# A table stage without gathers: every table row multiplied with every token

**Trace summary.** How to read it: one execution, slowest core, us unless ns; L and a number is a source line. 1 busy time by engine, 2 the same in 40 slices (tenths; PEclk the granted TensorE clock), 3 DMA queues, 4 the chain that set the end, 5 groups by cost and what they waited for, 6 DMA issues and landing times. The chain is left out here.

```text
span 3721.0 us, 39849 instructions
## 1 busy us (share of the span) xinstructions
PE 2554.3 (69%) x13803; PEld 1647.4 (44%) x13803; DVE 1784.5 (48%) x4647; ACT 970.6 (26%) x1991; POOL 902.1 (24%) x859
## 2 busy tenths in 40 slices
PE   6787499787767357167735547777777665888666
PEld 4534388354344146024413235565555543475222
DVE  4634000475465312337464754555545364233887
ACT  0223122103313112020412323333333332242323
POOL 1100100310000510610000036666666500000342
PEclk9987699799978678588965878878877877856767
DMA  6300244230211255340010051111112100000000
GB/s 153 110 8 19 103 177 161 73 57 17 52 33 30 72 162 170 93 89 4 23 56 0 0 134 50 50 51 47 49 46 55 34 23 0 23 0 0 0 0 23
DMA packets 116663, 209.29 MB, mean 56 GB/s; under 512 B 38439, under 2 KB 67879, under 8 KB 112912
## 3 DMA queue, kind: packets, MB, share of 16 engines
q1 hardware_dynamic: 63344, 102.69, 10.2%
q0 software_dynamic: 53152, 104.45, 9.6%
HBM read 240.40 MB, written 49.09 MB: 78 GB/s over the span
## 5 line engine op out<-in xcount | busy, mean ns | idle before, releaser
L2668 POOL DMA_INDIRECT L2f_G<-in_L2f_table,L2f_idx x512 | 524.8, 1025 | 323.1 <-issue 148.3
L2725 PE MATMUL psum<-L2f_G,L2f_diag 128*128 128x256 f32 x1024 | 319.7, 466 | 194.7 <-issue 109.2
L2725 PEld LDWEIGHTS psum<-L2f_G,L2f_diag 128*128 128x128 f32 x1024 | 234.9, 235 | 277.5 <-issue 142.2
L2903 DVE CUSTOM_DVE_ANT_0 L2f_junk<-L2f_G,L2f_X 128x256 bf16<-128x256 f32 x512 | 186.5, 422 | 43.8 <-issue 20.7
L2795 ACT ACTIVATE L2f_diag<-const,L2f_actd 128x128 f32<-128x128 f32 x528 | 161.3, 389 | 56.9 <-DVE L2f_actd L2917 27.2
L1624 PE MATMUL psum<-L3f_h,weights 128*128 128x512 f32 x128 | 102.3, 952 | 72.4 <-DVE L3f_h L1673 72.4
L989 PE MATMUL psum<-constb 128*128 128x256 bf16 x512 | 81.3, 283 | 95.3 <-ACT L2a_PT L1152 24.6
L2702 PE MATMUL psum<-xT,L2f_mw 128*128 128x256 f32 x512 | 123.3, 385 | 0.0
L2358 POOL DMA_INDIRECT slots_x<-L1f_rows,L1f_put x64 | 61.7, 964 | 249.6 <-ACT L1f_rows L2400 230.3
L2922 DVE TENSOR_TENSOR L2f_acc<-psum,xT 128x256 f32<-128x256 f32 x16 | 6.8, 425 | 227.8 <-PE psum L2732 131.6
L1468 PE MATMUL psum<-L0f_xeT,L0f_we 128*128 128x256 f32 x480 | 108.7, 386 | 0.9 <-DVE L0f_xeT L1503 0.9
(11 more groups left out here) (668 smaller groups left out, 5529.9 us busy)
## 6 DMA issues: line engine op xcount, KB each, us to landing
L1f_we<-in_L1f_w SPq DMA_DIRECT2D x32, 384.0 KB, 3.5
slots_x<-zeros POOLq DMA_DIRECT2D x16, 512.0 KB, 11.6
L1f_xe<-slots_x SPq DMA_DIRECT2D x32, 256.0 KB, 3.8
slots_y<-L1f_ye SPq DMA_DIRECT2D x32, 256.0 KB, 2.3
L2f_G<-in_L2f_table,L2f_idx POOLq DMA_INDIRECT x512
L2x_wb<-in_L2x_w SPq DMA_DIRECT2D x1, 4096.0 KB, 12.1
L0f_xe<-slots_x SPq DMA_DIRECT2D x15, 256.0 KB, 8.8
slots_y<-L0f_ye SPq DMA_DIRECT2D x15, 256.0 KB, 9.1
```

Of the source, the lines that this page charges most:

```text
L2668: nc.gpsimd.indirect_dma_start(out=G[:, h, k, :], out_offset=None, in_=ins["L2f_table"], in_offset=bass.IndirectOffsetOnAxis(ap=IDX[:, t, ...
L2725: mm = nc.tensor.matmul(ps[:, MIX_BANK + t % 2, 0:D], diag[:, i % 2, k, :], row[:, D:2 * D], start=(h == 0 and k == 0), stop=(h == HEADS - ...
L2903: e = V.tensor_tensor_reduce(out=junk[:, k, :], in0=row[:, 0:D], in1=X[:, t % 3, :], scale=1.0, scalar=0.0, op0=ALU.mult, op1=ALU.add, acc ...
```

**Old kernel.**

| what | value |
|---|---|
| time, median of 3 runs | 3717.32 us (3715.6 to 3724.05) |
| the profiled execution, its own time | 3723.21 us |
| span of its trace | 3721.0 us |
| TensorE busy over the span | 2554.3 us (69%) |
| VectorE / ScalarE / GpSimd busy | 1784.5 / 970.6 / 902.1 us |
| the table stage: first TensorE work to the first work of the norm behind it | 2162.9 to 2976.9 us |
| gathers of the stage (issue on GpSimd) | 512, 524.8 us busy |
| TensorE on the picks | 319.7 us busy, 194.7 us idle ahead of them |

**Reference program.**

```python
def _L2_ffn_ref(hidden_states, Wq, keys, down_embed, up_embed, Wg, Wu, Wd):
    ...
    q = jnp.transpose(q, (2, 0, 1, 3, 4))
    sim = jnp.einsum('pbthn,hkpn->pbthk', q, keys)
    sx, ix = jax.lax.top_k(sim[0], TOPK)
    sy, iy = jax.lax.top_k(sim[1], TOPK)
    all_scores = (sx[..., :, None] + sy[..., None, :]).reshape(b, t, HEADS, TOPK * TOPK)
    all_indices = (ix[..., :, None] * NUM_KEYS + iy[..., None, :]).reshape(b, t, HEADS, TOPK * TOPK)
    scores, pk = jax.lax.top_k(all_scores, TOPK)
    indices = jnp.take_along_axis(all_indices, pk, axis=-1)
    down = down_embed[indices]
    up = up_embed[indices]
    w = jnp.einsum('btd,bthkd->bthk', hidden_states, down)
    w = jax.nn.silu(w) * jax.nn.softmax(scores, axis=-1)
    experts_states = jnp.einsum('bthk,bthkd->btd', w, up)
    mlp = jax.nn.silu(hidden_states @ Wg.T) * (hidden_states @ Wu.T) @ Wd.T
    return mlp + experts_states
```

**Modification.** The stage now handles four chunks of 512 tokens. The 4096 table rows are 32 blocks of 128 rows (128 keys each). TensorE multiplies every block's down rows with all tokens of the chunk (`dot`), ScalarE writes silu of that to `W` (expert, token). VectorE turns the picks so that the 32 picks of a token lie on 32 partitions, and writes two sets of one-hots in bulk: `hot` (pick x 128 keys) and `A` (pick x 32 blocks, scaled by the softmax weight). Their product, one per token on 32 of the 128 contraction rows, gives the weight of every table row for that token (`mass`); VectorE multiplies `W` with it (`weigh`), and TensorE multiplies `W` with all up rows (`up`), accumulating in the same two banks as the dense part's `down`. The up products of a chunk alternate with the dot products of the next one. The table and the dense weights come by plain DMAs from the sync queue, the table once more for each chunk; GpSimd has no work in the stage. Best keys and pairs are found as before; the sum of each chunk is added to `xT` in place and normalised there. `landed` waits for a table block's DMA; `query` and `similar` are the products of before, the queries over 512 columns.

```diff
+    ROWS = 32
+    FT = 8
+    TILES = CH // P
+    HT = TILES * HEADS
     PICKS = HEADS * TOPK
+    UNITS = 2 * TILES
+    HALF = 16
+    BLOCKS = ROWS // 2
+    RING, HOT = 3, 3
+    OUT_BANK, DOT_BANK, MASS_BANK, QUERY_BANK, SIM_BANK = 0, 2, 4, 4, 6
+    SIM_AT = ({1: 0, 9: 1, 17: 2, 25: 3}, {3: 0, 8: 1, 13: 2, 18: 3})
+    EXP_AT = (31, 27)
...
+        W = sb("W", [P, ROWS, CH])
+        hot = sb("hot", [P, HOT, HALF, KEYS])
+        A = sb("A", [P, 2, 2 * HALF, ROWS])
+        table = sb("table", [P, RING, 2, 2 * D])
...
+        fw = c.tail["L3a"][:, 0:2 * 3 * D].rearrange("p (k n) -> p k n", k=2)
+        def mass_view(u):
+            t, half = divmod(u, 2)
+            seen = W[:, :, t * P:(t + 1) * P].rearrange("p x (i c) -> p i c x", i=4)
+            return seen[:, :, half * HALF:(half + 1) * HALF, :]
...
-                            nc.gpsimd.indirect_dma_start(
-                                out=G[:, h, k, :], out_offset=None, in_=ins["L2f_table"],
...
+                def dense(m):
+                    if m >= 2:
+                        sp.wait_ge(s["pk_down"].sem, s["pk_down"].at(m - 1))
+                    sp.dma_start(fw[:, m % 2, :], ins["L2f_mlp"][:, m % FT, :]).then_inc(s[mlp[m % 2]].sem, 16)
...
+                def dot(n, x):
+                    row = landed(n, x) if n == 0 else table[:, (n * BLOCKS + x // 2) % RING, x % 2, :]
+                    g = n * ROWS + x
+                    if x == 0 and n:
+                        pe.wait_ge(s["pk_hid"].sem, s["pk_hid"].at(n * FT))
+                    if x >= 2:
+                        pe.wait_ge(s["pk_act"].sem, s["pk_act"].at(g - 1))
+                    for j in range(DH):
+                        mm = nc.tensor.matmul(ps[:, DOT_BANK + x % 2, :], row[:, j * P:(j + 1) * P], c.xT[:, j, cols(n)],
+                                              start=(j == 0), stop=(j == DH - 1))
+                    mm.then_inc(s["pk_dot"].sem, 1)
...
+                def up(n, x):
+                    row = landed(n + 1, x)
+                    if x == 0:
+                        pe.wait_ge(s["pk_weigh"].sem, s["pk_weigh"].at((n + 1) * UNITS))
+                    for o_ in range(DH):
+                        mm = nc.tensor.matmul(ps[:, OUT_BANK + o_, :], row[:, D + o_ * P:D + (o_ + 1) * P], W[:, x, :],
+                                              start=False, stop=(x == ROWS - 1))
...
+                def mass(n, u):
+                    g, t, half = n * UNITS + u, u // 2, u % 2
+                    T_ = n * TILES + t
+                    pe.wait_ge(s["pk_hot"].sem, s["pk_hot"].at(g + 1))
+                    pe.wait_ge(s["pk_picked"].sem, s["pk_picked"].at(T_ + 1))
+                    if g:
+                        pe.wait_ge(s["pk_weigh"].sem, s["pk_weigh"].at(g))
+                    for k in range(HALF):
+                        for i in range(4):
+                            rows = slice(32 * i, 32 * i + 32)
+                            mm = nc.tensor.matmul(ps[:, MASS_BANK + i, k * ROWS:(k + 1) * ROWS], hot[rows, g % HOT, k, :],
+                                                  A[rows, T_ % 2, half * HALF + k, :], start=True, stop=True, skip_group_check=True)
+                    mm.then_inc(s["pk_mass"].sem, 1)
+
+                def gate_up(n, f):
+                    m = n * FT + f
+                    pe.wait_ge(s[mlp[m % 2]].sem, s[mlp[m % 2]].at(16 * (m // 2 + 1)))
+                    if f == 0:
+                        pe.wait_ge(s["pk_act"].sem, s["pk_act"].at((n + 1) * ROWS))
+                    else:
+                        pe.wait_ge(s["pk_hid"].sem, s["pk_hid"].at(m))
+                    for g in range(2):
                         for j in range(DH):
+                            mm = nc.tensor.matmul(ps[:, DOT_BANK + g, :], fw[:, m % 2, (2 * g + j) * P:(2 * g + j + 1) * P],
+                                                  c.xT[:, j, cols(n)], start=(j == 0), stop=(j == DH - 1))
                     mm.then_inc(s["pk_up"].sem, 1)
...
+                for o_ in range(4):
+                    query(0, o_)
+                for x in range(ROWS):
+                    dot(0, x)
+                    if x in SIM_AT[0]:
+                        similar(0, SIM_AT[0][x])
+                for n in range(NCH):
+                    for u in range(UNITS):
+                        mass(n, u)
+                        gate_up(n, u)
+                        if u:
+                            down(n, u - 1)
+                    for x in range(ROWS):
+                        up(n, x)
+                        if n + 1 < NCH:
+                            if x < 2:
+                                query(n + 1, 2 * x)
+                                query(n + 1, 2 * x + 1)
+                            dot(n + 1, x)
+                            if x in SIM_AT[1]:
+                                similar(n + 1, SIM_AT[1][x])
+                        if x == 2:
+                            down(n, FT - 1)
...
+                def expert(n, x):
+                    act.wait_ge(s["pk_dot"].sem, s["pk_dot"].at(n * ROWS + x + 1))
+                    nc.scalar.activation(W[:, x, :], ps[:, DOT_BANK + x % 2, :], ACT.Silu).then_inc(s["pk_act"].sem, 1)
...
+                def pick(n, t):
+                    T_ = n * TILES + t
+                    if T_ >= 2:
+                        dve.wait_ge(s["pk_mass"].sem, s["pk_mass"].at(2 * T_ - 2))
+                    shape = [P, 2 * HALF, ROWS]
+                    a = A[:, T_ % 2, :, :]
+                    link(V.tensor_tensor(a, w["iota"][:, 0:ROWS].unsqueeze(1).broadcast_to(shape),
+                                         TR[:, 0, t, :].unsqueeze(2).broadcast_to(shape), ALU.is_equal))
+                    V.tensor_tensor(a, a, TR[:, 1, t, :].unsqueeze(2).broadcast_to(shape), ALU.mult).then_inc(s["pk_picked"].sem, 1)
+
+                def key_rows(n, u):
+                    g, (t, half) = n * UNITS + u, divmod(u, 2)
+                    if g >= HOT:
+                        dve.wait_ge(s["pk_mass"].sem, s["pk_mass"].at(g - HOT + 1))
+                    shape = [P, HALF, KEYS]
+                    V.tensor_tensor(hot[:, g % HOT, :, :], w["iota"].unsqueeze(1).broadcast_to(shape),
+                                    TR[:, 2, t, half * HALF:(half + 1) * HALF].unsqueeze(2).broadcast_to(shape), ALU.is_equal)\
+                        .then_inc(s["pk_hot"].sem, 1)
+
+                def weigh(n, u):
+                    dve.wait_ge(s["pk_mass"].sem, s["pk_mass"].at(n * UNITS + u + 1))
+                    if u == 0:
+                        dve.wait_ge(s["pk_act"].sem, s["pk_act"].at((n + 1) * ROWS))
+                    seen = ps[:, MASS_BANK:MASS_BANK + 4, :].rearrange("p i (c x) -> p i c x", x=ROWS)
+                    V.tensor_tensor(mass_view(u), mass_view(u), seen, ALU.mult).then_inc(s["pk_weigh"].sem, 1)
+
+                def gated(n, f):
+                    m = n * FT + f
+                    dve.wait_ge(s["pk_silu"].sem, s["pk_silu"].at(m + 1))
+                    V.tensor_tensor(h_[:, m % 2, :], h_[:, m % 2, :], ps[:, DOT_BANK + 1, :], ALU.mult).then_inc(s["pk_hid"].sem, 1)
+
+                def add_out(n):
+                    dve.wait_ge(s["pk_out"].sem, s["pk_out"].at(n + 1))
+                    V.tensor_tensor(c.xT[:, :, cols(n)], ps[:, OUT_BANK:OUT_BANK + 2, :], c.xT[:, :, cols(n)], ALU.add)\
...
+                c.wait_weights(dve, name)
+                for n in range(NCH):
+                    for t in range(TILES):
+                        best_keys(n, t)
+                        best_pairs(t)
+                    experts(n)
+                    pick(n, 0)
+                    for u in range(HOT):
+                        key_rows(n, u)
+                    pick(n, 1)
+                    if n:
+                        add_out(n - 1)
+                    for u in range(UNITS):
+                        weigh(n, u)
+                        gated(n, u)
+                        if u + HOT < UNITS:
+                            key_rows(n, u + HOT)
+                        if u in (1, 3):
+                            pick(n, (u + 3) // 2)
+                add_out(NCH - 1)
...
+    down = g("down_embed").reshape(32, P, 2, P).transpose(3, 0, 2, 1).reshape(P, 32, 2 * P)
+    f["L2f_table"] = np.concatenate([down, g("up_embed").reshape(32, P, D).transpose(1, 0, 2)], 2)
```

More of the change, by code:

```diff
@@ L2609, in sb @@
+    BLOCKS = ROWS // 2
[3 more added lines that the diff above has]
+    EXP_AT = (31, 27)
+    with ExitStack() as work:
         def sb(nm, shape, dt=F32):
             return work.enter_context(nc.sbuf_tensor(f"{name}_{nm}", shape, dt))
-        mw = sb("mw", [P, 2 * DH * F + FT * D])
-        wg, wu, wd = mw[:, 0:DH * F], mw[:, DH * F:2 * DH * F], mw[:, 2 * DH * F:]
-        IDX = sb("idx", [P, NT, PICKS], U32)
@@ new lines, in peer_stage @@
+        table = sb("table", [P, RING, 2, 2 * D])
+        h_ = sb("h", [P, 2, CH])
+        sim = sb("sim", [P, 2, 4, KEYS])
+        sx = sb("sx", [P, 2, TILES, HEADS, TOPK])
```

(202 more changed lines are left out.)

204 lines of the change are left out of this document (69 added, 135 removed).

**Forecast.** TensorE alone was to bound the stage: 633 us of products, 19 similarity and up to 150 one-hot make 802; with idle time and 10 us extra about 825, 11 more than before. Likeliest 3728 us, range 3660 to 3790.

**Effect.** Change in run time: +1.2%.

The changed kernel takes 3758.5 us (median of 10 runs, 3753.8 to 3771.2) against 3718.0 us (10 runs, 3696.9 to 3726.0): ratio 1.0116, 95% interval 1.0096 to 1.0137. It is 1.2% slower. The profiled execution spans 3757.2 us.

A forecast was written before the change was run, and what follows sets the result against it.

The forecast's parts named there:

- That TensorE would become the only bound: Table stage: TensorE, multiplying the whole table with all tokens, was expected to be the bound by itself.
- 736 products of 512 columns at 0.86 us, 633 us: Table stage on TensorE: 256 dots, 256 up rows, 128 gate and up, 64 down, 32 queries, 633 us together.
- One-hot products, up to 150 us: Table stage on TensorE: 2048 products with 32 contraction rows, 4096 records at 37 ns each, up to 150 us.
- The rival way: One-hot products: 32 moving columns halve the record price, TensorE saves 75 us, time near 3655 us; chance of faster 0.37.
- TensorE idle in the first chunk, 13 us: First chunk of the stage: routing, one-hots and exponentials leave TensorE without work for about 13 us.
- Weighing 2.3 us, hidden: VectorE: 2048-element weighing about 2.3 us, under 6.5 us a unit in all against some 9.8 us of TensorE.
- 10 us for chunk changes, late weight blocks and the tail: Table stage: an allowance of 10 us added for chunk changes, weight blocks arriving late and the end.
- dense work holds the full clock, so little is lost to it: TensorE through the stage: dense work keeps clock 1.00, as in a row with 20.00 of 20 us busy.

**Why the prediction was right in direction and too small in size.**

The prediction was 3728 us, 10 us slower than before; measured were 3758.5 us, 40 us slower. The main cause of the measured outcome is TensorE's clock: in the parts of the stage with one-hot products it was granted at 0.78 to 0.84, and the 128 gate and up products, which stand behind them, took 172.8 us where the same products took 118.4 us near the full clock. Giving the one-hot products four times the columns raised the clock to 0.97 to 1.00 and cut the stage from 860.2 to 805.4 us; issuing the same products in shorter runs raised it to 0.93 to 1.00 and cut the stage to 817.1 us. The stage of the kernel before took 814.0 us. So with most of the clock's loss taken back the stage takes about what it took before, 8.6 us less or 3.1 us more, and the loss makes it slower.

That the direction came out right was in part luck. The prediction had the stage 11 us longer because it priced the one-hot products at up to 150 us and put 10 us on chunk changes and waits; both were too much. The 40 us that were measured came from the clock, for which it had put next to nothing. By an estimate the stage at full clock would have taken about 791 us (860.2 less 66 in the one-hot stretches and 3 at the first queries) and a few us of waiting for the weighing, up to 23 us less than before.

- That TensorE would become the only bound: right. It is busy throughout the stage but for 12.3 us and about 3 us of short waits, and chunk changes cost nothing.
- 736 products of 512 columns at 0.86 us, 633 us: the price held within about 2% for the dots, the up rows and the queries past the first ones, and within 4% for the down products. It failed for the gate and up products: from the start of one record to the start of the next they took 168 us instead of 110.
- One-hot products, up to 150 us: 130 us, of which 119 at full clock (32 runs of 3.71 us). The rival way, that 32 columns instead of 128 would halve the price of a record and bring 3655 us, did not happen: 128 records take 3.77 us with 32 columns and 3.85 with 128, so the columns were not what they cost.
- TensorE idle in the first chunk, 13 us: 12.3 us.
- Weighing 2.3 us, hidden: it takes 4.3 us, and it was still hidden; with half of it left out the stage took 863.9 us, no less. Only with the clock near full does TensorE wait for it, 4.6 us in the whole stage with 128 columns for each one-hot product and 1.9 us with the shorter runs.
- 10 us for chunk changes, late weight blocks and the tail: only about 3 us more for the first queries, which began at the lower clock (10.0 us for eight products), 1.3 us of waiting for weights and 1.7 us at the end.

The step that failed is "dense work holds the full clock, so little is lost to it". The row it rested on, 20.00 of 20 us busy at 1.00 in the kernel before, was of dense products, most of them with 256 columns, and it holds for the stretches of this stage that are like it (123.7 us each at 1.00). It was stretched over the one-hot products, which the profile also counts as busy. Counted from the start of one record to the start of the next, the 860 us of the stage are 222 for the dots, 223 for the up rows, 168 for the gate and up products, 57 for the down products, 31 for the queries, 17 for the similarity products, 130 for the one-hot products and 12.3 of idle time. Against the prediction's terms only the gate and up products are far above, by 58 us; the one-hot products are 20 us below.

The Trainium skill's page "TensorE: Matmul & The Clock Gate" says, under "What's actually happening", that the throttled clock is the default and that activity releases it. The trace agrees: the stage's first 10.0 us have a granted clock of 0.70, the 60.2 us of dense products behind them 1.00. The same page of the Trainium skill, under "HAM oscillation — how this bites in real kernels", names idle gaps as what brings the throttle back. The trace agrees for the one long gap (12.3 us idle, 0.67), but the clock also fell in a stretch with TensorE busy for 87.30 of 87.30 us, so on this kernel the absence of gaps in the records was not enough.

Why so little is gained even with the clock: the gathers, the dots on VectorE and the diagonals on ScalarE are gone, and with them a chain in which TensorE was busy for 546 of 748 us. But the table products that replace them cost TensorE 512 x 0.86 = 440 us, and the one-hot products 119 more at full clock. By the estimate above that leaves at most 23 us of gain.

**What to carry to other kernels.**

Price small products not only by their own time but by what they do to TensorE's clock for the dense products behind them: look at the granted clock of stretches of the same kind, not of the densest one. Where many small products must run, issue them in short runs between dense ones; here splitting runs of 3.7 us into runs of 1.9 us gave back 43 of the 46 us, though the dense products that were split for it took some 10 us more. A gather-free form that multiplies everything has its own floor, so add up TensorE's time at full clock first: here it was, by the estimate of 791 us against 814.0, not much lower than the time of the chain it replaced.

**What the runs showed of the hardware.**

- A stretch in which TensorE has no idle time can still be granted only 0.80 of its clock (87.30 of 87.30 us busy; 0.78 to 0.84 in the four one-hot stretches): one-hot products on 32 rows with 32 moving columns, in runs of 3.7 us, did it; with 128 moving columns the clock was 0.97 to 1.00, and in runs of 1.9 us 0.93 to 1.00.
- A record of a product on 32 rows costs 29.0 ns with 32 moving columns and 29.5 ns with 128 at full clock (3.71 us and 3.78 us from the first one to the dense product behind 128 records, four row groups taking turns). The Trainium skill's page "TensorE: Matmul & The Clock Gate" states, in its section "Wait — 56ns, not 53.3ns?", a floor of about 25 ns from start to start however few the columns; the runs lie near it.
- VectorE took 4.31 us for the 2048-element weighing and 2.29 us for a 2048-element one-hot. The weighing reads PSUM and walks SBUF in steps of 512 elements. The PSUM operand alone does not explain it: other products of an SBUF and a PSUM operand without such steps took 0.69 us for 512 elements in this stage, and in the kernel before one that subtracts a PSUM operand took 1.22 us for 1024. So the steps are the likely cause; no run changed them alone.
